# Mixture-of-experts rows moved by block through an inverse slot table, instead of by tile

## The edit

The rows go to DRAM once, in token order, by plain stores as they are normalised (twice in layer 0, one copy per pick; in layer 1 beside the residual row). A table of the token row of each slot is made on the chip: for each pick, the one-hot matrix of a token's place within its block (128 wide) is multiplied by the one-hot matrix of its block, scaled by the token's number in two parts. The weights of the slots are made in the same way, in three bf16 parts. Each block gathers its 128 rows through one column of the table; behind the down product VectorE applies the slot's weight and bias (and in layer 1 adds the residual); and each block scatters its result through the same table, in layer 0 to a DRAM buffer in token order, in layer 1 to the output itself. Layer 0's results come back by plain loads and are added to h. The block loops are written out instead of looped. There are three input buffers (NX), two result buffers (NY) and two PSUM banks for the down product.

```diff
 # GpSimd
-                for t in range(TILES):
-                    for j in range(PICKS[l]):
-                        at = bass.IndirectOffsetOnAxis(ap=slot[0:rows(t), j, t:t + 1], axis=0)
-                        nc.gpsimd.indirect_dma_start(out=xs[l], out_offset=at, in_=xall[0:rows(t), t, :],
-                                                     in_offset=None).then_inc(m["scattered"], 16)
-
-                pool.wait_ge(y_stored[l], 16 * (Y_CREDIT + BLOCKS[l]))
-                for t in range(TILES):
-                    for j in range(PICKS[l]):
-                        at = bass.IndirectOffsetOnAxis(ap=slot[0:rows(t), j, t:t + 1], axis=0)
-                        nc.gpsimd.indirect_dma_start(out=back[0:rows(t), j, t, :], out_offset=None, in_=ys[l],
-                                                     in_offset=at).then_inc(back_in[t], 16)
+                pool.wait_ge(rows_out[l], 16 * TILES * (l + 1))
+                pool.wait_ge(m["index_done"], 1)
+
+                def gather(b):
+                    k = b % NX
+                    if b >= NX:
+                        pool.wait_ge(m["x_turned"], b - NX + 1)
+                        if l == 1:
+                            pool.wait_ge(m["y_evac"], b - NX + 1)
+                    nc.gpsimd.indirect_dma_start(
+                        out=xb[k][:, 0:WIDE[l]], out_offset=None, in_=xd[l],
+                        in_offset=bass.IndirectOffsetOnAxis(ap=row[:, b:b + 1], axis=0)).then_inc(xb_in[l][k], 16)
+
+                def scatter(b):
+                    k = b % NY
+                    pool.wait_ge(m["y_evac"], b + 1)
+                    if b:
+                        pool.wait_ge(y_stored[l][(b - 1) % NY], 16 * ((b - 1) // NY + 1))
+                    if l == 0:
+                        nc.gpsimd.indirect_dma_start(
+                            out=yd, out_offset=bass.IndirectOffsetOnAxis(ap=row[:, b:b + 1], axis=0),
+                            in_=yb[k][:], in_offset=None).then_inc(y_stored[l][k], 16)
...
+                for b in range(NX):
+                    gather(b)
+                for b in range(BLOCKS[l]):
+                    scatter(b)
+                    if b + NX < BLOCKS[l]:
+                        gather(b + NX)
 # VectorE, ahead of the blocks
+                    n = st.did(V.tensor_tensor(inits[:, j, :, 0:nb], blocknos[0:R, 0:nb].unsqueeze(1).to_broadcast(own),
+                                               blockoff[:, j].unsqueeze(2).to_broadcast(own), ALU.is_equal))
                     st.after(n)
...
+                    for half in range(2):
+                        V.tensor_tensor(coded[:, half, j, :, 0:nb], inits[:, j, :, 0:nb], code[0:R, half, j].unsqueeze(
+                            2).to_broadcast(own), ALU.mult).then_inc(m["coded_done"], 1)
+                for j in range(picks):
+                    wide = (R, TILES, BLK)
+                    V.tensor_tensor(place[:, j], places[0:R].unsqueeze(1).to_broadcast(wide),
+                                    inblockf[:, j].unsqueeze(2).to_broadcast(wide), ALU.is_equal
+                                    ).then_inc(m["placed_done"], 1)
...
 # VectorE, a block
+                    if l == 0:
+                        n = st.did(V.tensor_scalar(ybase[:], bias, wslot[:, b:b + 1], None, ALU.mult))
+                    else:
+                        n = st.did(V.scalar_tensor_tensor(ybase[:], bias, wslot[:, b:b + 1], xb[b % NX][:, D:2 * D],
+                                                          ALU.mult, ALU.add))
+                    st.after(n)
                     dve.wait_ge(m["down_mm"], b + 1)
-                    dve.wait_ge(y_stored[l], b * 16 + 16 * Y_CREDIT)
-                    V.tensor_copy(yb[:], pm[0][:, 1, 0:D]).then_inc(m["y_evac"], 1)
+                    if b >= NY:
+                        dve.wait_ge(y_stored[l][b % NY], 16 * (b // NY))
+                    V.scalar_tensor_tensor(yb[b % NY][:], down_bank(b), wslot[:, b:b + 1], ybase[:],
+                                           ALU.mult, ALU.add).then_inc(m["y_evac"], 1)
 # TensorE
+                for j in range(picks):
+                    pe.wait_ge(m["placed_done"], j + 1)
+                    for t in range(TILES):
+                        n = rows(t)
+                        last = mm(index_bank[:, 0:2 * nb].rearrange("p (k b) -> p k b", k=2), place[0:n, j, t],
+                                  coded[0:n, :, j, t, 0:nb], j + t == 0, j == picks - 1 and t == TILES - 1)
+                last.then_inc(m["index_mm"], 1)
...
                 def turn_x(b):
-                    pe.wait_ge(xb_in[l], b * 16 + 16)
+                    pe.wait_ge(xb_in[l][b % NX], 16 * (b // NX + 1))
...
-                with pe.Fori(0, BLOCKS[l] - 2) as b:
+                for b in range(nb):
                     turn_h(b)
-                    up(b + 1)
-                    turn_x(b + 2)
+                    if b + 1 < nb:
+                        up(b + 1)
+                    if b + 2 < nb:
+                        turn_x(b + 2)
                     down(b)
 # SyncE
+            def store_rows(l):
+                for t in range(TILES):
+                    n, k = rows(t), t + l * TILES
+                    sp.wait_ge(L["normed2"], k + 1)
...
+            def load_back():
+                full = (TILES - 1) * R
+                for k in range(NY):
+                    sp.wait_ge(y_stored[0][k], 16 * len(range(k, BLOCKS[0], NY)))
+                first = [yd[at:at + full, :].rearrange("(t p) d -> p t d", p=R) for at in (T + 1, 0)]
+                for g, (lo, hi) in enumerate(GROUPS):
+                    for j in range(2):
+                        for part in (slice(0, KD), slice(KD, R)):
+                            sp.dma_start(back[part, j, lo:hi], first[j][part, lo:hi]).then_inc(back_in[g], 16)
```

More of the change, by code:

```diff
@@ L58 @@
 HALF = FF // 2
+SHIFT = 7
+assert 1 << SHIFT == BLK
+ROWS = (2 * T + 1 + BLK, 1 + T)
+WIDE = (D, 2 * D)
+SPLITS = 3
+NX = 3
+NY = 2
+GROUPS = ((0, 3), (3, 7), (7, TILES - 1))
 PER_PASS = (8, 2, 4)
@@ L177, in build @@
         pos = sb("pos", [R, TILES, EXPERTS])
-        picked = sb("picked", [R, TILES, EXPERTS])
+        picked = sb("picked", [R, 2, TILES, EXPERTS])
         slotf = sb("slotf", [R, 2, TILES])
         slot = sb("slot", [R, 2, TILES], I32)
+        inblock = sb("inblock", [R, 2, TILES], I32)
+        inblockf = sb("inblockf", [R, 2, TILES])
+        blockof = sb("blockof", [R, 2, TILES], I32)
+        blockoff = sb("blockoff", [R, 2, TILES])
         weight = sb("weight", [R, 2, TILES])
+        rest = sb("rest", [R, 2, TILES])
+        parts = sb("parts", [R, SPLITS, 2, TILES], BF16)
+        places = sb("places", [RP, BLK])
+        blocknos = sb("blocknos", [RP, max(BLOCKS)])
+        code = sb("code", [RP, 2, 2, TILES])
+        spare = sb("spare", [BLK, 2])
+        place = sb("place", [R, 2, TILES, BLK], BF16)
+        inits = sb("inits", [R, 2, TILES, max(BLOCKS)], BF16)
+        coded = sb("coded", [R, 2, 2, TILES, max(BLOCKS)], BF16)
+        weighted = sb("weighted", [R, SPLITS, 2, TILES, max(BLOCKS)], BF16)
+        found = sb("found", [BLK, max(BLOCKS)])
+        empty = sb("empty", [BLK, max(BLOCKS)])
+        rowf = sb("rowf", [BLK, max(BLOCKS)])
+        row = sb("row", [BLK, max(BLOCKS)], I32)
+        target = sb("target", [BLK, max(BLOCKS)], I32)
+        wpart = sb("wpart", [BLK, max(BLOCKS)])
+        wslot = sb("wslot", [BLK, max(BLOCKS)])
+        b2all = sb("b2all", [BLK, EXPERTS, D])
+        zero_rows = sb("zero_rows", [BLK, 2 * D])
         back = Room(w2_room.whole).take([R, 2, TILES, D])
-        xb = sb("xb", [BLK, D])
+        xb = [sb(f"xb_{k}", [BLK, 2 * D]) for k in range(NX)]
         xbT = sb("xbT", [KD + 1, 2, BLK])
@@ L190, in build @@
         hbT = room.take([128, FB, BLK])
-        yb = room.take([BLK, D])
+        yb = [room.take([BLK, D]) for _ in range(NY)]
+        ybase = sb("ybase", [BLK, D])
         def slots(name, shape, dt=F32):
@@ L389, in _ @@
             sp.wait_ge(zero_set, 1)
-            for l in range(2):
-                sp.dma_start(xs[l].rearrange("(b p) d -> p b d", p=BLK),
-                             xb[:].unsqueeze(1).to_broadcast((BLK, BLOCKS[l], D))).then_inc(zero_filled, 16)
+            sp.dma_start(xd[0][2 * T + 1:ROWS[0], :], zero_rows[:, 0:D]).then_inc(zero_out, 16)
+            sp.dma_start(xd[0][T:T + 1, :], zero_rows[0:1, 0:D]).then_inc(zero_out, 16)
+            sp.dma_start(xd[1][0:1, :], zero_rows[0:1]).then_inc(zero_out, 16)
             def load_w1(l):
@@ L416, in blocks, with load_b2 @@
[L416 to L425, removed]
+            def load_b2(l):
+                sp.dma_start(b2all[:], a[f"b2_{l}"].rearrange("e d -> (e d)").partition_broadcast(BLK).rearrange(
+                    "p (e d) -> p e d", e=EXPERTS)).then_inc(w_in[l], 16)
@@ L434, in _ @@
             load_w2(0)
-            blocks(0)
-            sp.wait_ge(M[0]["h_done"], TILES)
+            load_b2(0)
+            store_rows(0)
+            load_back()
```

(236 more changed lines are left out.)

145 lines of the change are left out of this document (68 added, 77 removed).

## The computation

```python
# layer 0 (x: tokens, xn: their layer norm with gain and shift)
logits = xn @ gate_w
top_logits, top_idx = jax.lax.top_k(logits, TOP_K)          # TOP_K = 2
top_gates = jax.nn.softmax(top_logits, axis=-1)
gates = jnp.zeros((T, EXPERTS), xn.dtype).at[jnp.arange(T)[:, None], top_idx].set(top_gates)
h = jax.nn.gelu(jnp.einsum('td,edh->teh', xn, w1) + b1, approximate=False)
y = jnp.einsum('teh,ehd->ted', h, w2) + b2
moe = jnp.einsum('ted,te->td', y, gates)                    # result: x + moe
# layer 1 (one expert a token, weighted by the largest probability)
h = jax.nn.gelu(jnp.einsum('td,edf->etf', xt, W1) + b1[:, None, :], approximate=False)
y = jnp.einsum('etf,efd->etd', h, W2) + b2[:, None, :]
out = jnp.take_along_axis(y, routes[None, :, None], axis=0)[0]
out = out * prob_max[:, None]                               # result: x + out
```

## Baseline

| what | us |
|---|---|
| median of 3 runs (805.73 to 812.54) | 810.54 |
| the profiled execution's own time | 807.55 |
| its span | 805.7 |
| PE busy | 584.3 (73%) |
| DVE busy | 342.9 (43%) |
| ACT busy | 212.7 (26%) |
| POOL busy | 176.0 (22%) |
| scatters of tiles (POOL, 33) busy | 44.8 |
| gathers of tiles (POOL, 33) busy | 45.7 |

### Profiler output for the unedited kernel

How to read it: one execution, slowest core, us unless ns; L and a number is a source line. 1 busy time by engine, 2 the same in 40 slices (tenths; PEclk the granted TensorE clock), 3 DMA queues, 4 the chain that set the end, 5 groups by cost and what they waited for, 6 DMA issues and landing times.

```text
span 805.7 us, 12547 instructions
## 1 busy us (share of the span) xinstructions
PE 584.3 (73%) x4390; PEld 458.3 (57%) x4391; DVE 342.9 (43%) x882; ACT 212.7 (26%) x364; POOL 176.0 (22%) x175
## 2 busy tenths in 40 slices
PE   1588688679997650699999960079999752999940
PEld 1267678546775540478777840047776641787730
DVE  2545566535764440134333323346665351332311
ACT  2001111104553400234444410024443200444400
POOL 2032343300111068000000018612231043000034
PEclk9988887859998555599999985569999655999985
DMA  9999111061000012011111102297000001111113
GB/s 222 243 287 230 43 43 43 0 201 36 2 2 2 1 36 52 23 37 38 35 34 39 34 26 51 65 216 227 2 2 2 1 21 36 34 38 35 34 29 78
DMA packets 50405, 51.97 MB, mean 64 GB/s; under 512 B 11987, under 2 KB 42952, under 8 KB 50368
## 3 DMA queue, kind: packets, MB, share of 16 engines
q1 hardware_dynamic: 40386, 40.73, 19.6%
q0 software_dynamic: 8448, 5.59, 3.1%
q10 hardware_dynamic: 1536, 5.16, 2.2%
HBM read 39.24 MB, written 12.09 MB: 64 GB/s over the span
## 4 chain that ended last, share of the span: by engine, by line
PE 65%; POOL 12%; DMA 8%; DVE 7%; issue 6%; ACT 1%; SPq 1%; POOLq 0%; DVEq 0%; ACTq 0%
PE pm L1099 28%; PE psq L1099 24%; PE pm L1102 7%; PE psq L1102 5%; POOL xs L624 5%; POOL w L631 5%; DMA tokbias<-in_tok_bias 3%; DMA w<-in_x 2%; DMA xs<-xall,slot 1%; DMA w<-ys,slot 1%; POOL small L571 1%; SPq L382 1%; DMA xb<-xs 0%; POOL scratch L602 0%; DMA ys<-scratch 0%
## 5 line engine op out<-in xcount | busy, mean ns | idle before, releaser
L1099 PE MATMUL psq<-w,xbT 97*128 (+1 forms) x344 | 124.6, 506 | 1.7 <-DVE xbT L995 0.9
L631 POOL DMA_INDIRECT w<-ys,slot x33 | 45.7, 1385 | 271.4 <-DMA ys<-scratch 262.0
L532 ACT ACTIVATE e_store<-psq 128x384 f32<-128x384 f32 x86 | 42.1, 490 | 221.3 <-PE psq L1099 221.3
L1099 PE MATMUL pm<-w,scratch 128*128 x516 | 91.2, 327 | 2.3 <-DVE scratch L1000 2.3
L1099 PEld LDWEIGHTS psq<-w,xbT 97*128 97x128 f32 (+1 forms) x344 | 64.7, 198 | 39.8 <-issue 7.3
L1099 PEld LDWEIGHTS pm<-w,scratch 128*128 128x128 f32 x516 | 83.0, 190 | 3.3 <-issue 2.7
L1102 PE MATMUL pm<-ident,xn 111*96 111x111 f32 (+1 forms) x66 | 15.0, 319 | 68.6 <-DVE xn L799 50.9
L1099 PE MATMUL pm<-qkv,xnT 96*111 96x384 f32 (+3 forms) x176 | 56.6, 451 | 1.9 <-ACT xnT L457 1.8
L624 POOL DMA_INDIRECT xs<-xall,slot x33 | 44.8, 1359 | 54.8 <-DVE slot L946 45.3
L532 ACT ACT_TABLE_LOAD x43 | 55.2, 1283 | 0.8
L995 DVE TENSOR_SCALAR xbT<-pm,gain,shift 96x128 f32<-96x128 f32 x52 | 18.9, 402 | 80.0 <-PE pm L1102 80.0
(11 more groups left out here) (169 smaller groups left out, 977.0 us busy)
## 6 DMA issues: line engine op xcount, KB each, us to landing
w<-in_w SPq DMA_DIRECT2D x4, 2304.0 KB
w<-in_w SPq DMA_DIRECT2D x12, 768.0 KB
w<-in_x ACTq DMA_DIRECT2D x12, 420.0 KB, 5.0
xb<-xs SPq DMA_DIRECT2D x43, 96.0 KB, 1.9
ys<-scratch SPq DMA_DIRECT2D x43, 96.0 KB, 1.6
w<-in_wsh SPq DMA_DIRECT2D x5, 720.0 KB
xs<-xb SPq DMA_DIRECT2D x1, 2496.0 KB, 10.3
xs<-xb SPq DMA_DIRECT2D x1, 1632.0 KB, 15.1
```

The lines of the kernel that those rows point to most:

```text
L532: nc.scalar.activation(hb[:, half * HALF:(half + 1) * HALF], ps[0][:, half, 0:HALF], ACT.Gelu).then_inc(m["gelu_done"], 1)
L631: nc.gpsimd.indirect_dma_start(out=back[0:rows(t), j, t, :], out_offset=None, in_=ys[l], in_offset=at).then_inc(back_in[t], 16)
L1099: return nc.tensor.matmul(dst, lhsT, rhs, start=first, stop=last, skip_group_check=True)
```

## Forecast, written ahead of the run

The prediction took indirect DMA waits to bound the kernel around the change, with TensorE bounding the block loops before it: 810.5 - 90 saved + 133 of waits in the loops + 12 for the clock = 865 us, range 828 to 908.

## On the chip

New time over old: 1.0652, so slower.

The kernel with the change took 863.47 us (median of 4 runs, 859.3 to 865.34) and the kernel before 811.54 us beside it: a ratio of 1.0652, 95% interval 1.0614 to 1.0689. It is 6.5% slower. The span of the profiled execution went from 805.7 to 863.5 us, 57.8 us more; the medians are 51.9 us apart, as single executions of one kernel differ by up to 9 us.

What follows compares the result with a forecast made beforehand.

Steps and rivals of the forecast that it cites:

- The circle: In the block loops, each block's result waits for the last one's through GpSimd's queue: 9.0 us a block instead of 5.42.
- scatter issue: In each block, GpSimd issues the scatter once the block's result has left PSUM: 1.36 us.
- gather to landing: In each block, from the gather behind the scatter in GpSimd's queue until its rows land: 4.1 us.
- turn to eviction: In each block, from TensorE's turn of the gathered rows to the end of the result's move from PSUM: 2.83 us.
- the four stretches: Before and after the expert blocks of layers 0 and 1: 27, 24, 15 and 24 us saved, 90 us.
- The growth of the loops: In both layers' block loops: 133 us more for waiting blocks and 12 us for the clock.
- The waits: In the block loops, 23 and 14 blocks each take 3.6 us more: 133 us.
- the lower clock: In the block loops, TensorE's granted clock may fall for part of them, stretching turn and product: 12 us added.
- The time of a block: In both layers' loops: 9.0 us instead of 5.42, including some 0.7 us of gaps.
- The rival: In the block loops, gathers land early enough to hide, blocks stay at 5.4 us: about 720 us; faster by over 1%: 0.10.

## Looking back

### Why the prediction was right

**The main cause.** The block loops grew by 143 us because each block waits for an indirect gather that GpSimd issues only behind the scatter of an earlier block's result, and TensorE needs those rows before the product whose result releases the next gather. With a fourth input buffer, the same transfers one block further ahead, the kernel took 720.5 us instead of 863.5 (0.884 of the kernel before instead of 1.065), and both loops had the lengths of the kernel before, 146.1 and 97.0 us against 147.5 and 97.2.

**The circle was forecast as what decides, and it did.** The prediction read from the order of the waits that a block can't be faster than scatter issue, gather to landing, and turn to eviction together. The trace shows this circle step by step; putting the gather ahead of the scatter in GpSimd's queue took layer 0's loop from 216.6 to 145.5 us and the kernel to 764.9 us.

**What the change saves was nearly right.** 27, 24, 15 and 24 us were forecast for the four stretches ahead of and behind the two loops, 90 in all; 30, 25, 11 and 20 were measured, 87 in all. The two smaller ones have plain reasons. In layer 1 the rows and their residuals are stored by 22 plain DMAs that SyncE issues one after the other, about 1.2 us each; they are the chain of waits from 651 us on, the last one lands at 678 us, and only then can the gathers start. At the end, 24 us saved of 29.4 would have left 5.4; 9.1 us are left behind the last eviction, with one scatter in them.

**The growth of the loops was right as a sum, 133 + 12 = 145 us forecast and 143 measured, but its terms were mis-sized and made up for each other.** To that extent the closeness of 865 to 863.5 us was luck. The waits were put at 133 us and were about 108, the lower clock at 12 and was about 35 (an estimate from the down products, below). The time of a block was forecast as 9.0 us in both layers. In layer 0 at full clock it is 7.88 us: the gather takes 2.69 us to land instead of the 4.1 read from the scatters of tiles (the tiles' own gathers took 4.5), and the scatter's issue 0.99 us instead of 1.36; the other way, turn to end of eviction took 3.58 us instead of 2.83, as the product's first weight load starts 0.42 us after the end of the awaited turn, where it had run beside it. So layer 0 was forecast 83 us worse and got 69 us worse, the clock's part included. In layer 1, 50 us were forecast and 73.6 measured. There 9.0 us nearly held at full clock: the one block whose product took 2.23 us is 8.85 us long, with wider rows that take 3.04 us to land and a scatter that starts 0.82 us after its eviction. Later gathers took up to 3.95 us; most of the excess is the clock.

**The clock was undersized.** The prediction foresaw that it falls and put down 12 us for that. Filling the waits with products that nothing uses took the kernel to 831.7 us and the loops down by 29 us, at a granted clock of 0.99 and 0.93 in place of 0.90 and 0.83. The down product of a block, 2.23 us at 2.4 GHz, took 3.2 to 3.9 us in 11 of the 23 blocks of layer 0 in which the circle acts, and 3.6 to 4.2 us in 13 of the 14 of layer 1, where the clock was at 1.2 GHz for part or all of it (granted 0.50 from 774 to 779 us, around a product of 4.2 us). As the product stands in the circle, all of that is added: 14.7 and 20.7 us, 35 in all. In the filled loop of layer 0, TensorE stood idle for only 0.21 us before the turn of the block looked at, instead of 1.58, and the clock stayed up.

The Trainium skill's page "TensorE: Matmul & The Clock Gate", section "HAM oscillation — how this bites in real kernels", describes a loop whose short groups of products alternate with waits for DMA and start at half clock again and again. This case's traces agree in part: the granted clock was 0.90 and 0.83 in the loops that wait and 0.98 in those that don't, but in layer 0 it fell in only about every second block, though TensorE waited in each.

**The rival.** It said that the gathers land early enough to hide, at about 720 us. This did not happen in the kernel as changed, but it is what the same change gives with one more buffer: 720.5 us. The estimate of the change without its circle was right.

### What to carry to other kernels

When a transfer moves into a loop, write down the circle from one block's result to the next block's input, through the queue of the engine that issues it, and compare its length with the time of a block; buffers help only by how many blocks they put between the two ends. A store that waits for this block's result, placed ahead of the next load in the same in-order queue, hands its wait to the load: issue the load first, or add a buffer. And where TensorE waits in each block, price the product in the circle at the lower clock too.

### What the runs showed of the hardware

Indirect transfers of 128 rows were quicker than those of 111 rows, though the gathers of layer 1 move twice the bytes a row. From issue to landing, scatters took 2.3 to 2.4 us (before: 4.1) and gathers 2.7 (2.6 in layer 0, 3.4 in layer 1; before: 4.5), and GpSimd issued one in 0.98 us (before: 1.36). The packets in the traces show a different split: 111 rows of 768 bytes went as 18 packets of 4608 bytes and 3 of 768, which is three equal shares of 37 rows, and 128 rows as 16 of 4608 and 16 of 1536, sixteen shares of 8 rows, and the sixteen ran side by side. No run here changed the number of rows alone, so how much of the difference this makes is not shown. The Trainium skill's page "DMA: Bandwidth & Descriptors", section "Why a DMA increments its semaphore by 16 and not by 1", says that a transfer is spread over the largest number of DMA engines, up to 16, that divides its slowest dimension: by that, as an estimate, 128 rows use 16 engines and 111 rows 3. The traces agree: their packets lie in 16 and in 3 equal shares. The page names exceptions; none is seen here.

Also unexpected: in layer 1, where the scatter carries a bounds check, GpSimd's issue started 0.82 us after the eviction that released it, against 0.27 us in layer 0 without one. That the check is the cause is not shown: with the gather put ahead of the scatter, layer 1's gather, which has no check, started 0.75 us after the eviction that released it. And twelve more products a block, useless ones, made layer 0's loop 15.0 us shorter, though it waits on DMA.
